# An audio tower on one core: all slot tables of the schedule laid out anew

## The chip, the cores and the metric

The kernel runs on one core of one Trainium2 chip. The time is device time in microseconds (us), from one launch; the kernel before takes 2711.98 us, the median of three runs (2710.95 to 2712.45). The engines of the core are TensorE (PE; PEld is its weight load), VectorE (DVE), ScalarE (ACT), GpSimd (POOL) and SyncE (SP), which here issues every DMA. Each engine works off its own list of instructions in order and waits on semaphores for the others.

## The reference

Each of 32 batches is a signal of 80000 samples and becomes a matrix of 626 frames by 128 features. Cut to what matters:

```python
h = mdct(x)                                   # frames times a windowed cosine table
n = layernorm(h)
# attention 1: four heads of 32; in each row only the 5 largest of 626 scores stay
Q1, K1, V1 = heads(n, Wq1), heads(n, Wk1), heads(n, Wv1)
local = merge(softmax(top5(Q1 @ K1.T / sqrt(32))) @ V1) @ Wo1.T + bo1
# attention 2: all scores stay
Q2, K2, V2 = heads(local, Wq2), heads(local, Wk2), heads(local, Wv2)
glob = merge(softmax(Q2 @ K2.T / sqrt(32)) @ V2) @ Wo2.T + bo2
h = h + layernorm(n + glob) * gamma + beta
# feed-forward: one expert for each pair of batches
a = layernorm2(layernorm(h)) @ attn_w.T + attn_b + layernorm(h)
h = h + gelu((gelu(a @ fc1.T + b1) @ fc2.T + b2) @ next_w.T + next_b)
```

## The kernel before, in words

A batch is held as five tiles of up to 128 rows (626 = 4 x 128 + 114). The program is a software pipeline over batches. Iteration j has two phases, X and Y, of 40 slots each. A slot is a place in the order and no stretch of time. In one iteration TensorE works on the scores of attention 1 of batch j and attention 2 of batch j-1, on the weights of attention 2 of batch j-2, on the feed-forward of batch j-3, and on the input of batches j+1 and j+2. What stands in which slot is written out by hand in tables, and each engine walks through the same tables:

- **S_AT**: 20 score tiles of each attention (lines 594 and 595: 314 and 312 columns, into one of two score buffers). VectorE takes from each the eight largest (attention 1, L827) or the maximum (attention 2, L830), and so frees the buffer. A tile is called S1.k or S2.k here.
- **T_AT**: 25 turned tiles (L610), the scores again, transposed and shifted by a limit for each row: 20 of two 256-column matmuls and 5 of four 114-column ones, called T1.i and T2.i. Each goes into a ring of three PSUM banks; ScalarE takes the exponential into one of six `prob` blocks (L739).
- **M_AT**: VectorE's masks on attention 1's blocks (L877), which keep the weights of the five largest.
- **V_AT**: 15 value blocks (L630 and L634), weights times values and times ones, into `product`; called V1.b and V2.b. **O_AT** copies `product` to `stage` (L749), **I_AT** takes the reciprocals (L889), **D_AT** multiplies (L894, "product" of VectorE).
- **UNITS**: the projections and the rest, which also pass through the ring of three banks: q1, k1, v1, q2, k2, v2 in two parts each, rows1 and rows2 (limits as rows, L664), mdct, turn, turn_n (transposes), wo2, mix, up (eight parts), down, next. A name such as k2.1 is part 1 of k2.
- **JOBS**: VectorE's limits and statistics, and ScalarE's two gelus.

An item of the ring waits until the item three places earlier has left its bank (`place_free`). For the parts of q and k that means twice: ScalarE writes a rounded half (L758), VectorE the rest (L917, `lo`), and only the second frees the bank.

SP's order is fixed by its own code and not by the tables: in each iteration the late limit rows of attention 2, `hxp` and `spill` (640 KB each), twelve transfers of q and k of attention 2 into `stack2` (line 508, 156.5 KB each), early limit rows of attention 1, the next input `xt`, the output, `h_old`, twelve transfers into `stack1`, late limit rows of attention 1, an expert's weights, early limit rows of attention 2. The twelve wait for the fourth `lo` (L917) of their attention; `xt` waits for mdct.1. S1.0 and S2.0 wait for the twelve transfers, T1.0 and T2.0 for the early limit rows, T1.20 and T2.20 for the late ones.

Of the kernel before, what the change touches and what calls it, by code (L numbers as in the profile page):

```python
# [67 lines left out]
class Plan:  # L68
# [12 lines left out]

    UNITS = {
        X: {
            0: [("v2", -2, 1), ("rows2", -2, 0)],
            3: [("next", -4, 1)],
            9: [("turn_n", -3, 0)],
            11: [("mix", -3, 0)],
            13: [("turn_n", -3, 1)],
            14: [("up", -3, 0)],
            15: [("v1", 0, 0), ("q2", -1, 0), ("rows2", -2, 1)],  # L90
            18: [("up", -3, 1)],
            20: [("k2", -1, 0), ("mix", -3, 1)],
            21: [("q2", -1, 1), ("up", -3, 2)],
            22: [("up", -3, 3), ("k2", -1, 1)],
            27: [("up", -3, 4)],
            30: [("up", -3, 5)],
            33: [("up", -3, 6)],
            34: [("v1", 0, 1)],
            37: [("up", -3, 7)],
            38: [("rows1", 0, 0)],  # L100
        },
        Y: {
            6: [("mdct", 2, 0)],
            9: [("turn", 1, 0)],
            10: [("turn", 1, 1)],
            14: [("q1", 1, 0)],
            15: [("wo2", -2, 0)],
            16: [("wo2", -2, 1)],
            20: [("q1", 1, 1)],
            21: [("mdct", 2, 1)],  # L110
            22: [("k1", 1, 0)],
            23: [("k1", 1, 1)],
            26: [("down", -3, 0), ("v2", -1, 0)],
            31: [("down", -3, 1)],
            36: [("rows1", 0, 1)],
            37: [("next", -3, 0)],
        },
    }


    S_AT = (
        (2, 6, 6, 8, 8, 11, 11, 14, 15, 20, 20, 21, 22, 22, 24, 29, 29, 32, 34, 39),
        (0, 1, 3, 5, 8, 8, 11, 11, 18, 18, 22, 22, 23, 24, 26, 27, 29, 34, 34, 40),
    )

    T_AT = (
        (4, 4, 4, 6, 7, 8, 10, 10, 12, 16, 18, 20, 22, 24, 24, 26, 28, 29, 31, 32, 37, 37, 37, 38, 39),
        (3, 4, 10, 11, 11, 14, 15, 16, 18, 19, 19, 23, 24, 24, 26, 30, 32, 32, 34, 37, 42, 42, 42, 42, 44),
    )

    M_AT = (9, 13, 16, 23, 23, 23, 31, 36, 36, 38, 40, 40, 40, 48, 48)

    V_AT = (
        (15, 15, 21, 21, 21, 24, 34, 34, 34, 34, 39, 39, 39, 41, 42),
        (22, 25, 25, 32, 32, 34, 34, 40, 40, 42, 46, 46, 48, 51, 51),
    )

    O_AT = (
        (22, 35, 42),
        (32, 43, 54),  # L140
    )

    I_AT = (
        (25, 33, 34, 34, 46),
        (32, 45, 49, 51, 52),
    )

    D_AT = (
        (33, 35, 48),
        (47, 51, 58),  # L150
    )

    JOBS = {
        X: {
            12: [("limits2", -2, 1)],
            30: [("limits1", 0, 0)],
            39: [("limits1", 0, 1)],
        },
        Y: {
            0: [("gelus", -3, 0)],  # L160
            20: [("stats_hh", -2, 0)],
            29: [("limits2", -1, 0)],
            31: [("stats_h2", -2, 0)],
            37: [("stats_h", 2, 0)],
        },
    }

# [93 lines left out]
def build(nc, xT, mats, cols, rows_in, experts, out):  # L261
# [6 lines left out]
    with ExitStack() as ctx:  # L268
# [524 lines left out]
        def _(dve):  # L793
# [78 lines left out]
            def mask(it, back, b):  # L872

                chunk, j = divmod(b, NT)
                here = prob[0:rows(j), plan.place_in(1, b, BLOCKS, RING), :, 0:CHUNK[chunk][1]]
                exponents(dve, it, back, 1, plan.last_turned(b))
                dve.scalar_tensor_tensor(here, here, KEPT, here, ALU.is_ge, ALU.mult).then_inc(masked, 1)  # L877
# [43 lines left out]
            def body(it):  # L921
                if it.index == -1:
                    prepare()
                for phase in (X, Y):
                    for slot in range(SLOTS):
# [5 lines left out]
                        for back, q, s in plan.t_phase(it, phase, slot):  # L931
                            for b in range(BLOCKS):
                                if plan.T_ATTN[q] == 0 and plan.M_AT[b] == s:
                                    mask(it, back, b)
# [177 lines left out]
```

## Time and profile before

The profiled execution took 2709.97 us; its instructions span 2708.2 us, at a mean granted TensorE clock of 0.973.

| engine | busy us | share of the span |
|---|---|---|
| PE | 2534.9 | 94% |
| PEld | 1909.3 | 71% |
| DVE | 2106.2 | 78% |
| ACT | 1621.3 | 60% |
| POOL | 1186.5 | 44% |

The 40 slices of the page show PE at 9 tenths from the third slice to the last but two, and the granted clock at full speed over the same slices; the fill at the start and the drain at the end are the only places with less. The queue of SP moved 219.53 MB and kept the 16 DMA engines busy for 33.0% of the span. A busy PE is not PE at its peak: a matmul that could not be followed at once can be drawn longer, so that starts are to be compared with starts.

### The profile page before, as it was taken

The page shows a single profiled execution, that of the slowest core. Times are in us where ns is not written, and L with a number is a line of the kernel's source. Part 1 is how long each engine was busy: PE and PEld are TensorE (multiplying, and loading weights), DVE is VectorE, ACT ScalarE, POOL GpSimd, SP SyncE. Part 2 cuts the span into 40 slices and gives each one's busy share as a digit, 9 for nine tenths or more (in the row PEclk, how much of TensorE's full clock was granted, in tenths as well). Part 3 has the DMA queues.
Part 4 walks back from the last instruction along what each step waited for, and adds up shares of the span by engine and source line. Part 5 has one row for each costly group of instructions (what it writes and reads, how often), then busy time and mean ns, then how long its engine had stood idle before and what let it go on. Part 6 is the DMA issues. An engine that isn't in the chain of part 4 may idle for free.

```text
span 2708.2 us, 68538 instructions
## 1 busy us (share of the span) xinstructions
PE 2534.9 (94%) x26322; PEld 1909.3 (71%) x26322; DVE 2106.2 (78%) x3794; ACT 1621.3 (60%) x3134; POOL 1186.5 (44%) x2059
## 2 busy tenths in 40 slices
PE   5799999999999999999999999999999999999985
PEld 4466777777777777777777777777777777777663
DVE  3688888888888888888888888888888888887630
ACT  1355666665666665666666566666656666765643
POOL 3114443455543445554344555434455534444433
PEclk6899999999999999999999999999999999999987
DMA  3323343333334334333323423432342343333121
GB/s 85 73 72 76 78 102 85 78 93 93 82 83 102 77 76 103 85 82 91 94 76 86 102 75 83 99 93 74 88 102 74 83 102 86 77 93 76 41 53 32
DMA packets 111154, 223.90 MB, mean 83 GB/s; under 512 B 18832, under 2 KB 38864, under 8 KB 110800
## 3 DMA queue, kind: packets, MB, share of 16 engines
q1 hardware_dynamic: 110832, 219.53, 33.0%
q8 instruction: 212, 3.47, 0.5%
q14 instruction: 110, 0.90, 0.1%
HBM read 49.22 MB, written 31.23 MB: 30 GB/s over the span
## 4 chain that ended last, share of the span: by engine, by line
PE 71%; DVE 13%; ACT 6%; issue 4%; POOL 4%; SPq 1%; DMA 1%; POOLq 0%; DVEq 0%; ACTq 0%
PE ring L610 15%; PE product L630 12%; PE product L634 10%; PE scores L594 6%; PE ring L697 5%; DVE prob L877 5%; PE ring L701 5%; PE scores L595 5%; DVE most L830 4%; PE ring L672 3%; PE ring L680 3%; POOL hh L1013 2%; DVE stat L906 1%; DVE parts L917 1%; PE ring L690 1%
## 5 line engine op out<-in xcount | busy, mean ns | idle before, releaser
L739 ACT ACTIVATE prob<-ring 128x512 f32<-128x512 f32 (+3 forms) x1600 | 868.8, 590 | 415.9 <-PE ring L610 373.2
L827 DVE MAX8 top<-scores 128x8 f32<-128x626 f32 (+1 forms) x640 | 495.1, 803 | 196.2 <-PE scores L595 191.1
L830 DVE TENSOR_REDUCE most<-scores 128x1 f32<-128x626 f32 (+1 forms) x640 | 490.1, 799 | 125.3 <-PE scores L595 120.4
L630 PE MATMUL product<-prob,val 128*32 128x256 f32 (+1 forms) x7680 | 528.3, 347 | 2.9 <-DVE prob L877 2.4
L634 PE MATMUL product<-prob,ones 128*32 128x256 f32 (+1 forms) x7680 | 516.1, 340 | 0.0
L877 DVE SCALAR_TENSOR_TENSOR prob<-prob 128x1024 f32<-128x1024 f32 (+3 forms) x480 | 476.8, 1026 | 19.1 <-ACT prob L739 19.1
L1049 POOL TENSOR_TENSOR gz<-gz,h_old 128x640 f32<-128x640 f32 x32 | 49.3, 1541 | 851.4 <-ACT gz L770 851.4
L889 DVE RECIPROCAL stage<-stage 128x128 f32<-128x128 f32 (+1 forms) x320 | 290.8, 918 | 120.3 <-ACT stage L749 120.2
L634 PEld LDWEIGHTS product<-prob,ones 128*32 128x32 f32 (+1 forms) x7680 | 239.6, 110 | 110.7 <-issue 0.9
L630 PEld LDWEIGHTS product<-prob,val 128*32 128x32 f32 (+1 forms) x7680 | 195.6, 109 | 154.4 <-issue 24.1
L749 ACT COPY stage<-product 128x512 f32<-128x512 f32 (+1 forms) x192 | 97.3, 507 | 262.9 <-PE product L634 262.9
L610 PE MATMUL ring<-stack1a 104*128 104x256 f32 (+3 forms) x960 | 167.7, 298 | 32.1 <-DVE parts L917 20.1
L610 PE MATMUL ring<-stack1b 104*128 104x256 f32 (+3 forms) x960 | 165.4, 295 | 26.3 <-DVE parts L917 22.5
L610 PE MATMUL ring<-stack2b 104*128 104x256 f32 (+3 forms) x960 | 180.7, 301 | 4.2 <-DMA stack2b<-limit_row 3.6
L697 PE MATMUL ring<-xaT,expert 128*128 128x242 f32 (+1 forms) x512 | 182.5, 439 | 1.0 <-ACT xaT L761 0.8
L610 PE MATMUL ring<-stack2a 104*128 104x256 f32 (+3 forms) x960 | 179.0, 298 | 0.4
L1013 POOL TENSOR_TENSOR hh<-xf,hxp 128x640 f32<-128x640 f32 x32 | 49.6, 1549 | 294.0 <-ACT xf L454 294.0
L610 PEld LDWEIGHTS ring<-stack1a 104*128 104x128 f32 (+1 forms) x960 | 135.6, 191 | 50.7 <-issue 25.6
L610 PEld LDWEIGHTS ring<-stack2b 104*128 104x128 f32 (+1 forms) x960 | 139.0, 190 | 37.6 <-issue 16.2
L610 PEld LDWEIGHTS ring<-stack1b 104*128 104x128 f32 (+1 forms) x960 | 134.7, 190 | 41.9 <-issue 20.8
L610 PEld LDWEIGHTS ring<-stack2a 104*128 104x128 f32 (+1 forms) x960 | 137.9, 189 | 34.2 <-issue 16.7
L701 PE MATMUL ring<-gT,expert 128*128 128x242 f32 (+1 forms) x512 | 151.2, 440 | 3.0 <-ACT gT L767 3.0
(140 smaller groups left out, 5025.9 us busy)
## 6 DMA issues: line engine op xcount, KB each, us to landing
stack1a<-parts SPq DMA_DIRECT2D x192, 156.5 KB, 3.7
stack1b<-parts SPq DMA_DIRECT2D x192, 156.5 KB, 3.7
stack2a<-parts SPq DMA_DIRECT2D x192, 156.5 KB, 3.7
stack2b<-parts SPq DMA_DIRECT2D x192, 156.5 KB, 3.6
spill<-hx SPq DMA_DIRECT2D x32, 640.0 KB, 5.9
hxp<-spill SPq DMA_DIRECT2D x32, 640.0 KB, 4.7
expert<-experts SPq DMA_DIRECT2D x32, 514.5 KB, 3.5
h_old<-h SPq DMA_DIRECT2D x32, 320.0 KB, 3.6
```

What stands on the lines that cost most here:

```text
L594: pe.matmul(scores[0:m, k % 2, S0:S1], q, kk[:, 0:N0], start=True, stop=True)
L595: pe.matmul(scores[0:m, k % 2, S1:S0 + C], q, kk[:, N0:C], start=True, stop=True).then_inc(scores_full, 1)
L610: mm = pe.matmul(ring[0:m, at, x * n_c:(x + 1) * n_c], both[:, 1, h, j * P:j * P + m], both[:, 0, h, lo_c:lo_c + n_c], start=True, stop=True)
L630: pe.matmul(product[h * DK:(h + 1) * DK, 0, 0:n_c], val[a][0:m, j, h * DK:(h + 1) * DK], weights[:, h, :], start=(j == 0), stop=False)
L634: mm = pe.matmul(product[h * DK:(h + 1) * DK, 1, 0:n_c], ones[0:m, :], weights[:, h, :], start=False, stop=(j == NT - 1))
L697: mm = pe.matmul(o[:, 0:n_c], expert[:, k * P:(k + 1) * P], xaT[:, lo_c:lo_c + n_c], start=True, stop=True)
L701: mm = pe.matmul(o[:, 0:n_c], expert[:, HID + k * D:HID + (k + 1) * D], gT[:, k, lo_c:lo_c + n_c], start=(k == 0), stop=(k == KH - 1))
L739: act.activation(prob[0:m, plan.place_in(phase, b, BLOCKS, RING), heads[0]:heads[-1] + 1, 0:n_c], ring[0:m, n % BANKS, 0:len(heads) * n_c] ...
L827: dve.max(top[0:m, k, :], src).then_inc(scores_free, 1)
L830: dve.tensor_reduce(most[0:m, k:k + 1], src, AX.X, ALU.max, negate=True).then_inc(scores_free, 1)
L877: dve.scalar_tensor_tensor(here, here, KEPT, here, ALU.is_ge, ALU.mult).then_inc(masked, 1)
L889: dve.reciprocal(here[:, 1, at:at + size], here[:, 1, at:at + size]).then_inc(inverse_found, 1)
```

## The change

All nine tables get new numbers. No function and no instruction changes; every engine but POOL and SP gets another order of the same instructions (the lists of POOL and SP are the same in both kernels, row for row). The diff, cut to a line or two of each kind:

```diff
     UNITS = {
         X: {
-            0: [("v2", -2, 1), ("rows2", -2, 0)],
-            3: [("next", -4, 1)],
...
+            24: [("rows2", -2, 1)],
+            26: [("q2", -1, 1), ("k2", -1, 1)],
...
+            38: [("rows1", 0, 0), ("up", -3, 7)],
         },
         Y: {
-            36: [("rows1", 0, 1)],
...
+            25: [("mdct", 2, 1), ("k1", 1, 1)],
+            32: [("rows1", 0, 1)],
...
     T_AT = (
-        (4, 4, 4, 6, 7, 8, 10, 10, 12, 16, 18, 20, 22, 24, 24, 26, 28, 29, 31, 32, 37, 37, 37, 38, 39),
...
-    M_AT = (9, 13, 16, 23, 23, 23, 31, 36, 36, 38, 40, 40, 40, 48, 48)
+    M_AT = (11, 15, 18, 21, 26, 28, 32, 32, 32, 33, 33, 37, 37, 43, 45)
...
     I_AT = (
-        (25, 33, 34, 34, 46),
+        (25, 26, 36, 41, 49),
```

Line numbers after the tables are three lower in the changed kernel (L917 is L914 there, and so on).

VectorE, slots X22 of the kernel before: the rests (`lo`, L917) of q2.1 and k2.1, the second of which lets SP send `stack2`.

```order
L827 MAX top<-scores 128x8
L917 SCALAR_TENSOR_TENSOR parts<-ring,fcol,parts 128x242
L827 MAX top<-scores 128x8 x2
L917 SCALAR_TENSOR_TENSOR parts<-ring,fcol,parts 128x242
L827 MAX top<-scores 128x8
L889 RECIPROCAL stage<-stage 128x128
```

VectorE, slots X25 and X26 of the changed kernel: the same two rests.

```order
L824 MAX top<-scores 128x8 x2
L886 RECIPROCAL stage<-stage 128x128 x2
L914 SCALAR_TENSOR_TENSOR parts<-ring,fcol,parts 128x242 x2
L824 MAX top<-scores 128x8 x4
L824 MAX top<-scores 114x8 x3
```

The two rests now stand together behind two maxima and two reciprocals; before, the second stood behind two maxima alone.

VectorE, phase Y of the kernel before, from the maximum of S2.12 to that of S2.13: three masks, then the rest of k1.1 (the `col` one of 242 columns).

```order
L830 TENSOR_REDUCE most<-scores 128x1
L877 SCALAR_TENSOR_TENSOR prob<-prob 128x1024
L877 SCALAR_TENSOR_TENSOR prob<-prob 114x1024
L877 SCALAR_TENSOR_TENSOR prob<-prob 128x1024
L917 SCALAR_TENSOR_TENSOR parts<-ring,col,parts 128x242
```

VectorE, phase Y of the changed kernel, from the mask behind q1's rests to the rest of k1.1.

```order
L874 SCALAR_TENSOR_TENSOR prob<-prob 128x1024
L827 TENSOR_REDUCE most<-scores 128x1
L874 SCALAR_TENSOR_TENSOR prob<-prob 128x1024
L914 SCALAR_TENSOR_TENSOR parts<-ring,col,parts 128x384
L827 TENSOR_REDUCE most<-scores 128x1 x3
L914 SCALAR_TENSOR_TENSOR parts<-ring,col,parts 128x242
```

The masks no longer stand right ahead of k1.1's rest; two of them, with a maximum between, stand ahead of k1.0's (384 columns).

TensorE, end of phase Y and start of phase X before: rows1.1, T1.19 and next, S2.19 and v2.1, rows2.0, two value blocks, S1.0, and then T1.20 (the four-matmul tiles of `stack1`).

```order
L664 MATMUL ring<-ident_r,limit 8x114
L610 MATMUL ring<-stack1a 114x256 x2
L706 MATMUL ring<-mat,yT 128x128 x4
...
L664 MATMUL ring<-ident_r,limit 8x128 x4
...
L594 MATMUL scores<-stack1b 128x314
L595 MATMUL scores<-stack1b 128x312
L610 MATMUL ring<-stack1a 128x114 x16
```

TensorE, the same stretch of the changed kernel, from S2.19: T1.20 and T1.21 stand ahead of three value blocks and of S1.0.

```order
L591 MATMUL scores<-stack2b 114x314
L592 MATMUL scores<-stack2b 114x312
L607 MATMUL ring<-stack1a 114x256 x2
L607 MATMUL ring<-stack1a 128x114 x8
...
L591 MATMUL scores<-stack1b 128x314
L592 MATMUL scores<-stack1b 128x312
L607 MATMUL ring<-stack1a 128x114 x8
```

T1.20 moved ahead of S1.0, while the transfers that S1.0 waits for and the limit rows that T1.20 waits for keep their order on SP.

## Rows read from the trace of the kernel before

**Rows 1.** Windows, the steady stretch: us, busy of each engine, clock, DMA share, GB/s.

```profile
447.00:2432.60 1985.60, 1927.24 (x20552) 1463.16 (x20550) 1644.62 (x2951) 1267.93 (x2452) 931.00 (x1600) 1.00 0.36 87
```

**Rows 2.** Waits of PE over the span: us in total, times, longest.

```profile
PE ring L610 <- DVE parts L917: 42.7, 44, 1.4
...
PE ring L610 <- DMA stack2b<-limit_row: 3.6, 1, 3.6
```

**Rows 3.** Timeline of PE, one iteration: start, us, what, idle before and its end.

```profile
1439.05 1.30 PE L610 MATMUL ring<-stack2a 104*128 104x256 f32 x6
...
1481.85 0.31 PE L594 MATMUL scores<-stack2b 96*128 96x314 f32 x1
...
1486.35 1.15 PE L684 MATMUL ring<-mat,attnT 128*128 128x128 f32 x8
1488.14 0.48 PE L610 MATMUL ring<-stack1a 104*128 104x256 f32 x2 [0.65 <-ACT xf L454]
...
1490.35 0.68 PE L672 MATMUL ring<-x1T,mat 128*128 128x242 f32 x2 [0.23 <-ACT prob L739]
...
1497.48 0.41 PE L594 MATMUL scores<-stack2b 96*128 96x314 f32 x1
...
1499.11 0.47 PE L610 MATMUL ring<-stack1a 104*128 104x256 f32 x2 [1.07 <-DVE parts L917]
```

**Rows 4.** Timeline of DVE, the masks ahead of k1.1's rest.

```profile
1495.10 3.48 DVE L877 SCALAR_TENSOR_TENSOR prob<-prob 128x1024 f32<-128x1024 f32 x3
```

**Rows 5.** Timeline of PE where nothing waits, from S1.13 to S2.0.

```profile
1461.04 0.31 PE L594 MATMUL scores<-stack1a 96*128 96x314 f32 x1
...
1461.34 0.40 PE L610 MATMUL ring<-stack2a 104*128 104x256 f32 x2
1461.57 0.81 PE L697 MATMUL ring<-xaT,expert 128*128 128x384 f32 x2
1462.22 0.57 PE L672 MATMUL ring<-attnT,wf 128*128 128x242 f32 x2
...
1468.62 0.64 PE L630 MATMUL product<-prob,val 128*32 128x256 f32 x8
...
1472.21 1.55 PE L610 MATMUL ring<-stack2a 104*128 104x114 f32 x12
...
1476.78 0.41 PE L594 MATMUL scores<-stack2b 96*128 96x314 f32 x1
```

**Rows 6.** Timeline of DVE, from S1.12's maximum to k2.1's rest.

```profile
1461.36 1.53 DVE L827 MAX8 top<-scores 128x8 f32<-128x626 f32 x2 [3.06 <-PE scores L595]
1463.39 0.47 DVE L917 SCALAR_TENSOR_TENSOR parts<-ring,fcol,parts 128x242 fp32r<-128x242 f32 x1 [0.50 <-ACT parts L758]
```

**Rows 7.** Groups of DVE in the steady stretch by form: busy us, mean ns.

```profile
L889 DVE RECIPROCAL stage<-stage 128x128 f32<-128x128 f32 x200 | 184.7, 934 | 59.2 <-ACT stage L749 59.2
L894 DVE TENSOR_TENSOR attnT<-stage 128x256 f32<-128x256 f32 x100 | 53.2, 532 | 2.6
L894 DVE TENSOR_TENSOR attnT<-stage 128x114 f32<-128x114 f32 x50 | 34.4, 689 | 0.0
L906 DVE BATCH_NORM_STATS2 stat<-hh 128x6 f32<-128x128 f32 x125 | 26.7, 281 | 9.4 <-POOL hh L1013 9.4
```

**Rows 8.** Timeline of SP's queue: start, us of issuing, what.

```profile
84.38 7.69 SPq L508 DMA_DIRECT2D stack1b<-parts  x12
...
1463.95 8.86 SPq L508 DMA_DIRECT2D stack2b<-parts  x12
...
1491.63 0.33 SPq L538 DMA_DIRECT2D xt<-xT  x1
...
1493.04 0.55 SPq L547 DMA_DIRECT2D h_old<-h  x1
```

**Rows 9.** Timeline of PE in the fill: S1.0 waits for its twelve transfers.

```profile
95.86 0.63 PE L594 MATMUL scores<-stack1b 96*128 96x314 f32 x1 [2.87 <-DMA stack1b<-parts]
```

**Rows 10.** Timeline of ACT, two exponentials behind the gelus.

```profile
1481.91 1.08 ACT L739 ACTIVATE prob<-ring 128x512 f32<-128x512 f32 x2
```

More of the change, by code:

```diff
@@ L83 @@
         X: {
-            0: [("v2", -2, 1), ("rows2", -2, 0)],
-            3: [("next", -4, 1)],
[L86 to L90, printed above, removed]
-            18: [("up", -3, 1)],
[L92 to L100, printed above, removed]
-        },
-        Y: {
[L103 to L114, printed above, removed]
-            36: [("rows1", 0, 1)],
-            37: [("next", -3, 0)],
+            5: [("v2", -2, 1)],
+            6: [("turn_n", -3, 0)],
+            11: [("turn_n", -3, 1)],
+            13: [("mix", -3, 0)],
+            14: [("v1", 0, 0)],
+            15: [("up", -3, 0), ("q2", -1, 0)],
+            18: [("up", -3, 1)],
+            21: [("up", -3, 2), ("k2", -1, 0)],
+            24: [("rows2", -2, 1)],
+            26: [("q2", -1, 1), ("k2", -1, 1)],
+            28: [("mix", -3, 1)],
+            30: [("up", -3, 3)],
+            31: [("v1", 0, 1)],
+            32: [("up", -3, 4)],
+            33: [("up", -3, 5), ("up", -3, 6)],
+            38: [("rows1", 0, 0), ("up", -3, 7)],
+        },
+        Y: {
+            1: [("mdct", 2, 0)],
+            7: [("wo2", -2, 0)],
+            11: [("wo2", -2, 1)],
+            14: [("turn", 1, 0), ("turn", 1, 1)],
+            17: [("q1", 1, 0), ("q1", 1, 1)],
+            18: [("down", -3, 0)],
+            22: [("k1", 1, 0), ("down", -3, 1)],
+            25: [("mdct", 2, 1), ("k1", 1, 1)],
+            32: [("rows1", 0, 1)],
+            34: [("v2", -1, 0)],
+            35: [("rows2", -1, 0)],
+            36: [("next", -3, 0), ("next", -3, 1)],
         },
@@ L121 @@
     S_AT = (
-        (2, 6, 6, 8, 8, 11, 11, 14, 15, 20, 20, 21, 22, 22, 24, 29, 29, 32, 34, 39),
-        (0, 1, 3, 5, 8, 8, 11, 11, 18, 18, 22, 22, 23, 24, 26, 27, 29, 34, 34, 40),
+        (2, 4, 5, 6, 9, 11, 15, 17, 17, 19, 25, 25, 27, 29, 31, 32, 33, 34, 34, 35),
+        (0, 1, 2, 4, 5, 6, 7, 10, 12, 15, 17, 21, 23, 23, 25, 26, 26, 33, 34, 39),
     )
     T_AT = (
-        (4, 4, 4, 6, 7, 8, 10, 10, 12, 16, 18, 20, 22, 24, 24, 26, 28, 29, 31, 32, 37, 37, 37, 38, 39),
-        (3, 4, 10, 11, 11, 14, 15, 16, 18, 19, 19, 23, 24, 24, 26, 30, 32, 32, 34, 37, 42, 42, 42, 42, 44),
+        (2, 2, 3, 3, 3, 4, 6, 6, 11, 14, 15, 17, 18, 21, 22, 23, 25, 32, 33, 34, 34, 34, 36, 39, 39),
+        (2, 5, 7, 8, 11, 11, 13, 17, 22, 23, 23, 25, 26, 28, 28, 29, 31, 33, 38, 39, 40, 40, 42, 42, 42),
     )
-    M_AT = (9, 13, 16, 23, 23, 23, 31, 36, 36, 38, 40, 40, 40, 48, 48)
+    M_AT = (11, 15, 18, 21, 26, 28, 32, 32, 32, 33, 33, 37, 37, 43, 45)
     V_AT = (
-        (15, 15, 21, 21, 21, 24, 34, 34, 34, 34, 39, 39, 39, 41, 42),
-        (22, 25, 25, 32, 32, 34, 34, 40, 40, 42, 46, 46, 48, 51, 51),
+        (13, 17, 17, 23, 23, 26, 26, 37, 37, 37, 43, 43, 45, 45, 46),
+        (28, 28, 28, 31, 31, 37, 37, 41, 41, 41, 42, 42, 45, 49, 49),
     )
     O_AT = (
-        (22, 35, 42),
-        (32, 43, 54),
+        (24, 37, 44),
+        (32, 41, 49),
     )
     I_AT = (
-        (25, 33, 34, 34, 46),
-        (32, 45, 49, 51, 52),
+        (25, 26, 36, 41, 49),
+        (35, 39, 47, 50, 54),
     )
     D_AT = (
-        (33, 35, 48),
-        (47, 51, 58),
+        (39, 43, 51),
+        (47, 50, 60),
     )
@@ L154 @@
         X: {
-            12: [("limits2", -2, 1)],
-            30: [("limits1", 0, 0)],
-            39: [("limits1", 0, 1)],
+            9: [("limits2", -2, 1)],
+            34: [("limits1", 0, 0)],
+            36: [("limits1", 0, 1)],
         },
@@ L160 @@
             0: [("gelus", -3, 0)],
-            20: [("stats_hh", -2, 0)],
+            15: [("stats_hh", -2, 0)],
             29: [("limits2", -1, 0)],
-            31: [("stats_h2", -2, 0)],
-            37: [("stats_h", 2, 0)],
+            32: [("stats_h2", -2, 0)],
+            33: [("stats_h", 2, 0)],
         },
```

## The prediction, made before the changed kernel ran

> **What bounds the kernel now.** I read the windows first, then the waits of TensorE, then the timelines of single places. The windows [rows 1] show the steady stretch: 1985.60 us hold 25 iterations of 79.42 us, the granted clock is 1.00 throughout, and TensorE is busy for 1927.24 us of them. VectorE comes next with 1644.62 us. So TensorE bounds, at 2.3 us of visible idle time an iteration, and since its instructions are the same after the change, only its waits can differ. A waiting matmul is often drawn long and not as idle time, so I compare starts with starts. Where nothing waits, a score tile takes .30 us (1461.04 to 1461.34), a 256-column turned tile .23, a part of `up` .65 [rows 5]. The list of waits [rows 2] names what TensorE waits for most that this change can touch: VectorE's rests at L917 (42.7 us in 44 times). The chain of the steady part is therefore TensorE's own order plus a few waits for the ring of three banks.
>
> **The waits that the new order takes away.** All are read from one iteration [rows 3]; each is the distance of two starts less the same work at its clean price.
> - T1.14 stands behind S2.14 and needs the bank of k1.1. From 1497.48 to 1499.11 there pass 1.63 us, where a score tile followed by a turned tile takes .41 (the row's own length): 1.22 lost. Its cause is on VectorE: three masks of 3.48 us together [rows 4] ahead of k1.1's rest.
> - T1.7 behind wo2.0: 1486.35 to 1488.14 is 1.79. Clean, four 128-column parts take about .87 (a third of `up`'s .65 [rows 5] each), so .92 is lost; the profile draws .65 of it as idle.
> - q1.1 at 1490.35 waits .23 for an exponential.
> - Between the gelus and wo2.0: from S2.5 at 1481.85 to wo2.0 at 1486.35 are 4.50 us. The work between is three score tiles (.90), five turned tiles (1.20), two turns (about .55) and q1.0 (.65), 3.30 in all, so 1.20 is lost to exponentials queued behind ScalarE's gelus, at .54 us each [rows 10].
> - T2.0 to T2.2 at 1439.05 take 1.30 as a group; three at .30 are .90: .40 lost.
>
> That is 1.22 + .92 + .23 + 1.20 + .40 = 3.97 us an iteration. Wherever it goes, something else is late next, and this is what I price now.
>
> **What takes their place on the ring.** The gelus stand where they stood, and T1.1 to T1.5, wo2 and the turns still follow them. Value blocks V2.10 to V2.14 now lie between and need no exponential, but the exponentials remain behind the gelus. Bounds: .5 (the value blocks cover the rest) to 1.20 (as before); I take .95, nearer to the row. K1.0's rest now stands behind two masks and a maximum: two thirds of 3.48 [rows 4] and half of 1.53 [rows 6], 3.09 against 3.48 before, so T1.10 waits up to 1.22 - .39 = .83, and T1.14, which still needs an exponential of its group, perhaps .12 more. Bounds 0 and 1.22; I take .95. The turned tiles of attention 2 at the start of X now stand in two groups: 0 to .40, I take .25. Together 2.15.
>
> **The new wait at S2.0 (call it d).** S2.0 needs the twelve `stack2` transfers, and SP sends them when k2.1's rest is through. Before, k2.1 starts at 1462.22 [rows 5], VectorE waits .50 for ScalarE's half, does the rest at 1463.39 [rows 6], and SP starts at 1463.95 [rows 8], 1.73 after k2.1. Now two maxima, two reciprocals and q2.1's rest stand ahead. The reciprocals take 2 x .934 [rows 7] = 1.87; they fill the .50 of waiting, and q2.1's rest adds about .40: 1.73 + 1.87 - .50 + .40 = 3.50. From the first issue to TensorE's start on the last tile's arrival the fill shows 84.38 to 95.86, 11.48 [rows 8, 9], where S1.0 really waits (2.87). In the steady part S2.0 starts 12.83 after the first issue (1463.95 to 1476.78 [rows 5, 8]), with its data there by then, so 12.83 is an upper bound. TensorE needs from k2.1 to S2.0 before 14.56 (1462.22 to 1476.78 [rows 5]). In the new order this stretch has two score tiles more (+.60), four turned tiles fewer (-.95), three narrow value blocks fewer (about -1.3: the four wide ones from 1468.62 to 1472.21 take .90 each [rows 5], these have under half the columns), one part of `up` with another item's neighbours (+.30) and mix.1 (about +.85): 14.1. So d is 3.50 + 11.48 - 14.1 = .9 to 3.50 + 12.83 - 14.1 = 2.2. A further reason lies on the side of the upper end: rows2.1 moved from X15 to X24, and SP sends `hxp` and `spill`, 640 KB each, right behind it, so these now run beside the twelve. I take the middle, 1.5.
>
> **The new wait at T1.20 (call it e).** T1.20 needs the late limit rows of attention 1, which SP issues behind the twelve `stack1` transfers. Before, T1.20 stood behind S1.0, which waits for the twelve anyway. Now it stands ahead of it. In the new order mdct.1 and k1.1 stand side by side. SP first sends `xt` (1491.63, right behind mdct.1, which follows q1.1's 1490.35 by .5), then the output and `h_old` until 1493.59 [rows 8], about 2.7 after mdct.1's start. The twelve follow at +2.8 and take 7.69 to issue [rows 8], so the limit rows are issued at +10.6. TensorE's own work from mdct.1 to T1.20, added up from the clean prices, is about 13.7. If the limit rows pass the bytes of the twelve, they are there in time and e is 0. If they come last, they land at 2.8 + 11.48 = 14.3 to 2.8 + 12.83 = 15.6, and e is .6 to 1.9. I take .95, the middle of 0 to 1.9.
> By the Trainium skill ("DMA: Bandwidth & Descriptors", section "Queues, rings and completion order") each DMA engine takes the descriptors of one ring in the order in which they were put there; all of SP's transfers are on one queue, so by that rule e is .6 to 1.9 and the sum some 9 us longer, without it e is 0 and the sum some 28 us shorter. No run here shows the landing of limit rows behind the twelve.
>
> **The drain.** At the end of the run T2.0 once waits 3.6 us for limit rows [rows 2]. Rows2.0 moves from X00 to Y35, ahead by several us: -3 us, once.
>
> **The products.** VectorE's products of 114 columns take 689 ns on average and those of 256 columns 532 [rows 7], which can't be their work alone; at 532 x 114 / 256 = 237 the narrow ones would save .45 each, and the wide ones perhaps .1. With two narrow and four wide in an iteration (50 and 100 in 25) that is 1.3 us of VectorE's time. It hides behind TensorE: VectorE waits elsewhere, for scores 3.06 at one place [rows 6]. I count it at nothing; the cost if the cover is missing is a rival below.
>
> **The sum.** Lost an iteration after: 2.15 + 1.5 + .95 = 4.60; before 3.97: +.63. Over 30 iterations (25 steady ones and some five at the ends that hold most of the same waits) +19, drain -3: +16. The profiled execution took 2709.97, so 2726; the median of the runs shown, 2711.98, is 2 above it: 2728.
>
> **Rivals.**
> - *The transfers keep up (the other side).* d at its lower end .9 and e 0: 2.15 + .9 = 3.05 against 3.97, -.92 x 30 - 3 = -31: 2681. For it: 11.48 is a measured landing, and limit rows are small. Against it: `hxp` and `spill` at the same time. It decides from d + e = 1.8 downwards: below that the kernel is faster.
> - *Both wait in full.* d 2.2, e 1.9: 2.15 + 4.1 = 6.25, +2.28 x 30 - 3 = +65: 2777. For it: three transfers of one queue in a row; against it: a wait of TensorE gives the ring and VectorE time to catch up, so the 2.15 shrinks.
> - *VectorE's time is on the path after all.* The masks and products that stood beside GpSimd's additions give back 1.3 us, and this arrives at TensorE through the rests and maxima: 30 x 1.3 = 39, against the +16 of the transfers: 2689. For it: L917 leads the waits [rows 2]. Against it: the three masks of 3.48 are 1.16 each [rows 4] and hold no excess that I can see; only the products do.
> By the Trainium skill ("SBUF — State Buffer", section "SBUF: two separate sides") a port pair that VectorE and GpSimd share is held for a whole instruction, also by a VectorE operation with two SBUF inputs against a GpSimd operation that reads SBUF. The products of 689 ns agree with it; the masks of 1.16 us, beside which no wide addition stood, say nothing.
> - *Nothing to tell apart.* d + e near 1.8: what the ring gives, the transfers take: 2712.
>
> **How the numbers follow.** Forecast .37 (its own range 2718 to 2745), both in full .13, transfers keep up .27, VectorE on the path .06, nothing to tell apart .17. Changes under .2% (5.4 us) can't be told from none by a measurement of this kernel. Faster .33, same .17, slower .50. The range from 2678 to 2762 leaves about one in ten on either side.
>
> **What would show it.** Scores waiting for DMA at S2.0: .9 to 2.2 an iteration shows d; none, the first rival. T1.20 waiting for `limit_row`: e. The wait of the ring for VectorE's rests should fall from 42.7 to near 25 and no stretch like 1497.48 to 1499.11 should remain. The narrow products should fall below .4 us. The steady stretch of 25 iterations should be 1985.6 + 16 long. The prediction is wrong if TensorE's period falls while S2.0 and T1.20 do wait: then the ring held more than I found.

## The result: 7.6% slower, and the profile after

The changed kernel takes 2913.91 us, the median of four runs (2910.95 to 2930.8), against 2711.47 us for the kernel before on the same chip; the ratio is 1.076, with a 95% interval from 1.0719 to 1.0801. The forecast was 2728 us, with a range from 2678 to 2762. The direction was right and the size was not: +202 us and not +16. The profiled execution took 2914.42 us.

The windows of the changed kernel, to set beside [rows 1]; here the window holds exactly 20 iterations (columns: window, its length, busy time of PE, PEld, DVE, ACT and POOL with instruction counts, granted clock, DMA share, GB/s).

```profile
504.81:2241.60 1736.79, 1615.58 (x16440) 1225.00 (x16441) 1324.59 (x2360) 1027.30 (x1960) 734.93 (x1282) 0.96 0.35 80
```

1736.79 / 20 = 86.84 us an iteration, where [rows 1] gave 79.42: 7.4 us more. The granted clock, 1.00 before, is .96. VectorE's work hardly grew (1324.59 / 20 = 66.2 us an iteration against 1644.62 / 25 = 65.8). So nearly all of this is time in which engines wait, plus time at a lower clock.

The waits of the changed kernel (us in total, times, longest):

```profile
POOL h L1018 <- DMA h_old<-h: 121.4, 26, 6.4
...
DVE stat L903 <- POOL h L1018: 86.7, 27, 10.0
...
PE scores L591 <- DMA stack2b<-parts: 32.8, 16, 3.2
PE scores L591 <- DMA stack2a<-parts: 32.5, 16, 4.9
...
PE ring L607 <- DMA stack1a<-limit_row: 28.4, 15, 3.5
PE ring L607 <- DMA stack1b<-limit_row: 27.4, 14, 2.9
...
PE ring L607 <- DVE parts L914: 2.9, 7, 1.9
...
PE ring L607 <- DMA stack2b<-limit_row: 2.5, 1, 2.5
```

The last line but one answers to the first of [rows 2]: VectorE's rests cost the ring 42.7 us before and 2.9 now. That part of the change did what it should. The four lines of PE above it are the two forecast waits, d at S2.0 and e at T1.20, in nearly every iteration. The first two lines are a wait that the prediction did not price: GpSimd waits for `h_old`, and VectorE's statistics wait for GpSimd.

One passage from phase Y into phase X, TensorE's timeline (start, us, what, idle before and what ended it):

```profile
1281.15 0.49 PE L607 MATMUL ring<-stack1a 104*114 104x256 f32 x2
1282.73 0.40 PE L591 MATMUL scores<-stack2b 96*114 96x314 f32 x1 [1.09 <-DVE most L827]
...
1283.11 0.40 PE L607 MATMUL ring<-stack1a 104*114 104x256 f32 x2
1285.17 1.16 PE L607 MATMUL ring<-stack1a 104*128 104x114 f32 x8 [1.67 <-DMA stack1a<-limit_row]
1286.26 1.08 PE L627 MATMUL product<-prob,val 128*32 128x256 f32 x8
...
1289.58 0.61 PE L627 MATMUL product<-prob,val 114*32 114x256 f32 x8
```

T1.18 to S2.19 takes 1.58 us, T1.19 to T1.20 2.06, where .33 and .24 would be clean. Then the value blocks V1.7 and V1.8: the eight matmuls of a row take 1.08 us, while the same eight of V1.9 take .61, as in [rows 5] (.64). The same stretch in the windows, TensorE alone (window, length, busy, clock, DMA share, GB/s), shows why:

```profile
1282.00:1284.00 2.00, 0.78 (x4) 1.00 1.06 207
1284.00:1286.00 2.00, 0.83 (x8) 1.00 0.65 139
1286.00:1288.00 2.00, 2.00 (x23) 0.52 0.06 16
1288.00:1290.00 2.00, 2.00 (x28) 0.63 0.00 0
1290.00:1292.00 2.00, 2.00 (x25) 1.00 0.00 0
```

TensorE was busy for 1.61 of 4 us, and right behind that the granted clock falls to its lower level (.5 of full speed, 1.2 GHz and not 2.4); from 1290 on it is back at 1.00. While TensorE waits, the DMA share is 1 at first (1.06, then .65): the 16 DMA engines are full.

What they are full of shows SP's queue in phase Y of the same iteration (start, us of issuing):

```profile
1268.85 0.33 SPq L535 DMA_DIRECT2D xt<-xT  x1
1269.29 0.40 SPq L540 DMA_DIRECT2D out<-gz  x1
1269.74 0.40 SPq L541 DMA_DIRECT2D out<-gz  x1
1270.25 0.55 SPq L544 DMA_DIRECT2D h_old<-h  x1
1270.90 8.19 SPq L505 DMA_DIRECT2D stack1b<-parts  x12
1279.21 0.80 SPq L513 DMA_DIRECT2D stack1a<-limit_row  x1
```

Before [rows 8], 5.5 us lay between the end of `h_old`'s issue (1493.04 + .55) and the first of the twelve (1499.05, shown below with the run "before, mdct.1 late"); now it is .1 us. GpSimd and VectorE in the same iteration:

```profile
1275.90 1.55 POOL L1018 TENSOR_TENSOR h<-xf,hxp 128x640 f32<-128x640 f32 x1 [5.19 <-DMA h_old<-h]
```

```profile
1277.49 1.06 DVE L903 BATCH_NORM_STATS2 stat<-h 128x6 f32<-128x128 f32 x5 [3.32 <-POOL h L1018]
1278.47 3.49 DVE L874 SCALAR_TENSOR_TENSOR prob<-prob 128x1024 f32<-128x1024 f32 x3
1281.88 0.80 DVE L827 TENSOR_REDUCE most<-scores 114x1 f32<-114x626 f32 x1
```

VectorE stands for 3.32 us in front of the statistics; behind them are three masks and the maximum that S2.19 needs, and so S2.19 is late too.

Averages over the 20 iterations, start to start, give the sum of the loss: S2.0 2.61 - .45 = 2.16 us; T1.20 2.27 - .24 = 2.03; S2.19 1.20 - .33 = .87; matmuls at the lower clock behind these waits (mdct.0 2.51 - 1.70 = .81, V1.7 to V1.9 1.46, T1.20 and T1.21 .37) 2.64. That is 7.70, more than the 7.41 by which the iteration grew: by this sum the new order without them would be faster than the old one.

One loss stands outside this sum: from S1.7 to S1.8 there pass 1.01 us on average, .37 in the kernel before. S1.8 waits for a maximum, and VectorE is late with it because short instructions ahead of it became long. VectorE, GpSimd and TensorE in one iteration:

```profile
956.16 1.26 DVE L865 CAST limit<-most 128x4 fp32r<-128x4 f32 x1
957.46 1.47 DVE L867 TENSOR_TENSOR limit<-most,limit 128x4 fp32r<-128x4 f32 x1
```

```profile
955.86 1.54 POOL L1001 TENSOR_TENSOR hx<-hraw,row 128x640 f32<-128x640 f32 x1
957.36 1.55 POOL L1005 TENSOR_TENSOR hx<-x,row 128x640 f32<-128x640 f32 x1
```

```profile
962.47 0.41 PE L591 MATMUL scores<-stack1b 96*128 96x314 f32 x1 [0.74 <-DVE top L824]
```

VectorE's two limits of four columns end with GpSimd's two additions of 640 columns. Where no such addition stands beside them, they take at most .4 us each. In 11 of the 20 iterations these limits, or once a product of 256 columns, fell beside an addition, and S1.7 took .78 to 1.44 us; in the other nine it took .58. In the kernel before, the limits stood beside none.

The products answer to [rows 7]:

```profile
L891 DVE TENSOR_TENSOR attnT<-stage 128x256 f32<-128x256 f32 x101 | 49.6, 492 | 0.9
...
L891 DVE TENSOR_TENSOR attnT<-stage 128x114 f32<-128x114 f32 x50 | 13.2, 264 | 0.0
```

The narrow ones fell from 689 to 264 ns, the wide ones from 532 to 492. That is 1.0 us of VectorE's time in an iteration, but the limits just shown took 1.1 us more (842 and 664 ns on average over the steady stretch, 220 and 163 before).

### The profile page after: what moved, and what is told of

It reads as the page before. It is cut to its first block, busy times and chain, and to the rows that moved or that the text cites. A ratio compares the mean times of both kernels' runs of the same rounds, so it can differ in the third digit from the quotient of the medians.

```text
span 2912.6 us, 68449 instructions
## 1 busy us (share of the span) xinstructions
PE 2633.3 (90%) x26322; PEld 1986.0 (68%) x26322; DVE 2127.1 (73%) x3794; ACT 1639.5 (56%) x3134; POOL 1177.1 (40%) x2059
## 4 chain that ended last, share of the span: by engine, by line
PE 43%; DVE 18%; SPq 17%; DMA 11%; issue 6%; ACT 2%; POOL 2%; POOLq 0%; DVEq 0%; ACTq 0%
SPq L505 15%; PE ring L607 9%; PE product L627 8%; PE product L631 7%; PE scores L591 5%; DVE most L827 4%; DVE top L824 3%; PE scores L592 3%; DVE stage L886 3%; PE ring L647 3%; DVE prob L874 3%; DMA stack2b<-parts 3%; DMA stack2a<-parts 3%; DMA stack1a<-limit_row 3%; DMA stack1b<-limit_row 2%
## 5 line engine op out<-in xcount | busy, mean ns | idle before, releaser
L874 DVE SCALAR_TENSOR_TENSOR prob<-prob 128x1024 f32<-128x1024 f32 (+3 forms) x480 | 501.1, 1061 | 158.8 <-ACT prob L736 158.8
L827 DVE TENSOR_REDUCE most<-scores 128x1 f32<-128x626 f32 (+1 forms) x640 | 500.3, 803 | 152.2 <-PE scores L592 145.9
L627 PE MATMUL product<-prob,val 128*32 128x256 f32 (+1 forms) x7680 | 554.4, 362 | 1.4 <-DVE prob L874 0.6
L631 PE MATMUL product<-prob,ones 128*32 128x256 f32 (+1 forms) x7680 | 538.5, 353 | 0.0
L607 PE MATMUL ring<-stack1a 104*128 104x256 f32 (+3 forms) x960 | 176.8, 298 | 34.4 <-DMA stack1a<-limit_row 28.4
L607 PE MATMUL ring<-stack1b 104*128 104x256 f32 (+3 forms) x960 | 175.1, 295 | 30.9 <-DMA stack1b<-limit_row 27.4
L961 POOL TENSOR_TENSOR part<-stat 128x5 f32<-128x5 f32 x96 | 100.9, 1051 | 219.1 <-DVE stat L903 219.1
L607 PEld LDWEIGHTS ring<-stack1a 104*128 104x128 f32 (+1 forms) x960 | 144.9, 198 | 59.2 <-DMA stack1a<-limit_row 31.9
L591 PE MATMUL scores<-stack2b 96*128 96x314 f32 (+1 forms) x320 | 128.5, 405 | 50.2 <-DMA stack2b<-parts 32.8
L591 PE MATMUL scores<-stack2a 96*128 96x314 f32 (+1 forms) x320 | 126.1, 397 | 47.1 <-DMA stack2a<-parts 32.5
## 6 DMA issues: line engine op xcount, KB each, us to landing
stack1a<-parts SPq DMA_DIRECT2D x192, 156.5 KB, 4.4
stack1b<-parts SPq DMA_DIRECT2D x192, 156.5 KB, 4.3
stack2a<-parts SPq DMA_DIRECT2D x192, 156.5 KB, 4.5
stack2b<-parts SPq DMA_DIRECT2D x192, 156.5 KB, 4.9
```

Source lines behind the costliest of these rows:

```text
L591: pe.matmul(scores[0:m, k % 2, S0:S1], q, kk[:, 0:N0], start=True, stop=True)
L607: mm = pe.matmul(ring[0:m, at, x * n_c:(x + 1) * n_c], both[:, 1, h, j * P:j * P + m], both[:, 0, h, lo_c:lo_c + n_c], start=True, stop=True)
L627: pe.matmul(product[h * DK:(h + 1) * DK, 0, 0:n_c], val[a][0:m, j, h * DK:(h + 1) * DK], weights[:, h, :], start=(j == 0), stop=False)
L631: mm = pe.matmul(product[h * DK:(h + 1) * DK, 1, 0:n_c], ones[0:m, :], weights[:, h, :], start=False, stop=(j == NT - 1))
L827: dve.tensor_reduce(most[0:m, k:k + 1], src, AX.X, ALU.max, negate=True).then_inc(scores_free, 1)
L961: pool.tensor_tensor(total_, means[0], means[1], ALU.add).then_inc(step, 1)
```

## The experiments

Theory A: the loss is the waits for transfers that are late, the statistics behind them, and the lower clock behind each longer wait. Theory B: the new order itself is slow, and where one wait is taken away another appears. Theories C to G concern single steps; each is stated in the expectation of its run. "An iteration" is always the mean of 20.

| kernel | us (median) | against before, 95% interval | an iteration, us |
|---|---|---|---|
| before | 2711.47 | | 79.43 |
| after | 2913.91 | 1.0719 to 1.0801 | 86.84 |
| reciprocals later | 2898.24 | 1.0632 to 1.0745 | 85.53 |
| rows2.1 early | 2869.66 | 1.0551 to 1.0613 | 85.00 |
| limit rows first | 2809.96 | 1.0331 to 1.0395 | 82.83 |
| h_old first | 2806.39 | 1.0318 to 1.0381 | 82.71 |
| matmuls in the waits | 2842.48 | 1.0461 to 1.0503 | 84.46 |
| all four | 2715.35 | 1.0004 to 1.0023 | 79.25 |
| mended | 2681.96 | .9869 to .9902 | 78.34 |
| before, mdct.1 late | 2795.49 | 1.0287 to 1.0330 | 82.58 |
| rows2.1 early, h_old first | 2737.17 | 1.0081 to 1.0111 | 79.97 |
| mended, limit rows last | 2715.44 | 1.0007 to 1.0029 | 79.43 |
| mended, T1.5 later | 2693.38 | .9917 to .9950 | 78.86 |

### The wait at S2.0: late issue or crowded transfers?

Reciprocals later:

```diff
-        (25, 26, 36, 41, 49),
+        (27, 27, 36, 41, 49),
```

> The changed kernel with one edit: the two reciprocals that stand ahead of k2.1's rest on VectorE go behind it (slot 27). Theory A (the waits for transfers and the fall of the clock behind them are the loss): SP starts the twelve stack2 transfers some 1.5 us after k2.1 and not 3.3, the wait at S2.0 falls from 2.2 us an iteration to about .4, mdct.0 behind it no longer runs at the lower clock (.8 us an iteration): -2.6 us x 30, about 2836 us. Theory B (the new order itself is slow and the waits only show it elsewhere): the time stays within 25 us of 2914. Theory C (the landing is set by hxp and spill beside the twelve, not by the issue): the wait falls by less than 1 us, about 2880.

Measured: 2898.24 us. SP's first issue moved from 3.32 us behind k2.1 to 1.94 on average, near to what was expected, but the last of the twelve landed 14.53 us behind the first issue, and not 13.27 as in the changed kernel: 1.94 + 14.53 = 16.47 us behind k2.1 against 16.59. What was gained at the issue was given back at the landing. S2.0's wait fell to .93 us because TensorE came later. The edit cost something itself, which I had not seen: the two reciprocals now stand ahead of the maximum of S1.13.

```profile
1224.15 1.75 DVE L886 RECIPROCAL stage<-stage 128x128 f32<-128x128 f32 x2
1225.81 1.46 DVE L824 MAX8 top<-scores 128x8 f32<-128x626 f32 x2
```

```profile
1226.62 0.41 PE L591 MATMUL scores<-stack1a 96*128 96x314 f32 x1 [1.05 <-DVE top L824]
```

S1.15 waits 1.05 us for a buffer, and from v1.1 to S1.15 there pass 1.15 us more than in the changed kernel, on average. Theory A as I had stated it falls on its "the issue is late" half; C remains. The time decides nothing here: there are two runs, 2885.52 and 2910.97 us, and their median lies within the 25 us that theory B allowed.

Rows2.1 early:

```diff
+            15: [("up", -3, 0), ("q2", -1, 0), ("rows2", -2, 1)],
...
-            24: [("rows2", -2, 1)],
```

> The changed kernel with one edit: rows2.1 at X15, where it stood before the change, so that hxp and spill (640 KB each) are sent some 8 us ahead of the twelve stack2 transfers and not right ahead of them. The issue of the twelve stays 3.3 us behind k2.1. Theory C (hxp and spill beside the twelve delay the landing): last landing 11.8 us behind the first issue and not 13.4, S2.0's wait falls from 2.2 us an iteration to .6, the low clock behind it goes: -2.4 us x 30, about 2842. Theory A without contention (the issue alone is late): the wait stays above 1.8 us, 2900 to 2925.

Measured: 2869.66 us, and what was expected of the landing: 11.94 us on average behind the first issue (11.57 to 12.52) and not 13.27. The issue is unchanged. S2.0's wait fell from 2.16 to .87 us, and mdct.0 behind it ran at full speed. The gain of 1.84 us an iteration is smaller than forecast (2.4) because T1.20's own wait and the lower clock behind it grew by some .6. So of d's 2.16 us, 1.3 are `hxp` and `spill` beside the twelve.

### The waits at S2.19 and T1.20: who is late?

H_old first:

```diff
-                if plan.has(it, 3):
-                    computed(sp, it, 2, "mdct", 1)
-                    sp.sem_inc(passed, 1)
-                    sp.dma_start(xt[:], xT[it.index + 3]).then_inc(x_in, 16)
                 if plan.has(it, -4):
...
                     sp.dma_start(h2_old[:], h2[:]).then_inc(h2_kept, 16)
+                if plan.has(it, 3):
+                    computed(sp, it, 2, "mdct", 1)
+                    sp.sem_inc(passed, 1)
+                    sp.dma_start(xt[:], xT[it.index + 3]).then_inc(x_in, 16)
```

> The changed kernel with SP's order altered: output and h_old are sent before xt, so they no longer wait for mdct.1. Theory A with the waits independent of one another: VectorE's statistics no longer wait 3.3 us for GpSimd's h, S2.19's wait of .9 us goes, the twelve have less beside them and T1.20 waits about 1 less: -2 us x 30, about 2855. Theory D (S2.19 and T1.20 wait in a row for the same landing, which is fixed by mdct.1): S2.19's wait goes, but T1.20's grows by as much; only less traffic beside the twelve counts: 2880 to 2914.

Measured: 2806.39 us, the largest single gain, and more than either theory gave. The waits of this kernel:

```profile
DVE stat L903 <- POOL h L1018: 15.2, 3, 10.0
...
PE ring L607 <- DMA stack1a<-limit_row: 12.3, 12, 2.6
...
PE ring L607 <- DMA stack1b<-limit_row: 7.8, 8, 2.0
```

GpSimd no longer waits for `h_old`, VectorE's statistics wait 15.2 and not 86.7 us, S2.19 is on time, and T1.20's wait fell from 55.8 to 20.1 us instead of growing by what S2.19 gave back: theory D falls. The twelve land 12.56 us behind their first issue and no longer 14.35. V1.7 to V1.9 ran at the lower clock in 3 of the 20 iterations and not in 16 (V1.7 and V1.8 take 1.01 and .98 on average, clean .89 and .86). Some .4 of the 4.1 us gained an iteration are the step from S1.7 to S1.8, where the limits now mostly miss GpSimd's additions.

Limit rows first:

```diff
-                if plan.has(it, 1):
-                    send_stack(it, 0, 1)
                 if plan.has(it, 0):
                     send_limits(it, 0, 1, 0)
+                if plan.has(it, 1):
+                    send_stack(it, 0, 1)
...
-            32: [("rows1", 0, 1)],
+            18: [("down", -3, 0), ("rows1", 0, 1)],
```

> The changed kernel with one thing altered: rows1.1 stands behind down.0 (slot Y18, before Y32) and SP sends its limit rows ahead of the twelve stack1 transfers instead of behind them. Theory A: T1.20's wait of 1.8 us an iteration goes and with it the low clock over V1.7 to V1.9 (about 1.7); S1.0 may now wait up to .5 for the twelve: -3.1 to -3.6 us x 30, about 2810. Theory B: the wait moves to S1.0 in full, within 30 us of 2914.

Measured: 2809.96 us. T1.20 does not wait, S1.0 behind it doesn't either, and V1.7 to V1.9 run at full speed. GpSimd still waits 106.1 us for `h_old`. So the place of the limit rows behind the twelve makes T1.20 wait: the same bytes ahead of them are there in time. Rows1.1 moved too, but its old place did not hold the limit rows up: in the changed kernel they are issued right behind the twelve (1270.90 + 8.19, then 1279.21). Again some .4 of the 4.0 us gained an iteration are the step from S1.7 to S1.8. In the changed kernel T1.20 starts at 1285.17, 6.0 us behind the issue of its limit rows at 1279.21, and 14.3 behind the first issue of the twelve, which land 14.35 behind it on average. The trace has no landing of the limit rows; over the 20 iterations T1.20 starts between 1.8 us before and .3 us after the last of the twelve has landed. So the limit rows come about when the last of the twelve do. By the Trainium skill ("DMA: Bandwidth & Descriptors", section "Queues, rings and completion order") each DMA engine takes the descriptors of one ring in order; the trace agrees with that rule, and of e's two cases it was the one with it.

Before, mdct.1 late:

```diff
-            21: [("mdct", 2, 1)],
...
-            26: [("down", -3, 0), ("v2", -1, 0)],
+            26: [("mdct", 2, 1), ("down", -3, 0), ("v2", -1, 0)],
```

> The kernel before the change with one entry of its tables moved: mdct.1 from Y21 to Y26, ahead of down.0. SP's xt waits for it, and behind xt stand the output, h_old and the twelve stack1 transfers. Theory A (mdct.1's place carries the loss of phase Y): h_old leaves 8 us later, GpSimd and VectorE wait for it, S1.0 waits about 1.5 us for the twelve and the clock falls behind it: 2755 to 2860. Theory B: the old order has slack enough: within 10 us of 2712.

Measured: 2795.49 us, from one entry in the old tables. Its waits:

```profile
POOL h L1020 <- DMA h_old<-h: 82.7, 26, 5.0
...
DVE stat L905 <- POOL h L1020: 66.2, 26, 10.0
...
PE scores L593 <- DMA stack1a<-parts: 19.7, 11, 12.8
```

The first does not stand among the waits of the kernel before, and of the second there are two cases with 11.5 us. Of the third, 12.8 us are one wait in the fill, which the kernel before has too; in the steady part S1.0 comes .62 us later behind V1.8 than before, and not the 1.5 expected. The lower clock is granted for 54.6 us between 447 and 2400 us, before never. So the place of mdct.1, which lets SP send `xt` and all that stands behind it, is enough to bring the same kind of loss into phase Y of the old order: 3.15 us an iteration. Not all of it is broken down, and the edit also puts mdct.1 behind k1.0 and k1.1 in the ring, which this run does not separate. The twelve land 13.77 us behind their first issue here, in the kernel before 11.74. For comparison the twelve of the kernel before, 5.5 us behind the `h_old` of [rows 8]:

```profile
1499.05 8.34 SPq L508 DMA_DIRECT2D stack1b<-parts  x12
```

### The clock

Matmuls in the waits:

```diff
+                if k == 0 and phase == 1:
+                    for _ in range(2):
+                        pe.matmul(scores[:, 0, 0:384], wq2, mat[:, 0:3, :]..., start=True, stop=True)
                 if k == 0:
                     pe.wait_ge(stacked[phase], ...)
```

and the same into the ring ahead of T1.20's wait. So that the added matmuls come between, the waits for a free score buffer and a free bank now stand ahead of the waits for DMA.

> The changed kernel with work added: ahead of TensorE's waits for DMA at S2.0 and at T1.20 stand two matmuls of 384 columns each (about 1.3 us), whose results are overwritten. They fill most of the 2.2 and 1.8 us in which TensorE waits there. Theory A (the waits' idle time brings the clock down): the granted clock in the steady part stays at 1.00, mdct.0 takes 1.7 us and V1.7 and V1.8 .9, the iteration is 2 to 2.7 us shorter although work was added: 2835 to 2860. Theory E (the clock falls for another reason): the low stretches stay and the time is 2914 or more.

Measured: 2842.48 us, with 2.6 us of matmuls more in an iteration. TensorE at S2.0 in this kernel:

```profile
1209.10 1.51 PE L587 MATMUL scores<-mat 128*128 128x384 f32 x4
1211.40 0.41 PE L594 MATMUL scores<-stack2b 96*128 96x314 f32 x1 [0.80 <-DMA stack2b<-parts]
...
1212.09 1.95 PE L653 MATMUL ring<-mat,xt 128*128 128x128 f32 x16
1213.79 0.39 PE L594 MATMUL scores<-stack2b 96*128 96x314 f32 x1
```

The data come no earlier, but mdct.0 takes 1.70 us to the next matmul (1212.09 to 1213.79) where the changed kernel took 2.51 on average. Between 447 and 2400 us the lower clock is granted for 23.9 us in all, against 153.6 in the changed kernel. The clock falls because TensorE idles. The iteration is 2.4 us shorter with more work in it; 2.1 of that are the matmuls behind the two waits, over a quarter of the loss, and .2 the step from S1.7 to S1.8.

### Taken together, and a better kernel

All four: the edits reciprocals later, rows2.1 early, limit rows first and h_old first in one.

> The changed kernel with four things altered: the two reciprocals behind k2.1's rest; rows2.1 at X15 as before, so that hxp and spill are sent well ahead of stack2; late limit rows of attention 1 ahead of the stack1 transfers (rows1.1 at Y18); h_old and output ahead of xt. Theory A: the waits for transfers (2.2, 1.8 and .9 us) and the low clock (about 2.7) go, the iteration falls from 86.8 to about 78 us: 2640 to 2665 us, faster than before the change. Theory B: other waits take their place and the time stays over 2712 us.

Measured: 2715.35 us, 50 us above what theory A gave and over the 2712 of theory B: another wait has taken their place. One by one the four edits gained 11.3 us an iteration, together 7.6, as they shorten the same waits. The waits for transfers are gone (apart from two at the start, of 12.6 and 6.6 us, no line of TensorE's waits for DMA is above 3.3 us in the whole run) and the clock is never at the lower level between 447 and 2400 us, but S1.15 waits 1.2 us in each iteration for the reciprocals at slot 27. The next kernel has them at slot 36, behind the last maximum of phase X:

```diff
-        (27, 27, 36, 41, 49),
+        (36, 36, 36, 41, 49),
```

> The kernel of all four edits, but with the two reciprocals at slot 36, behind the last maximum of attention 1, instead of slot 27, where the maximum of S1.13 stood behind them and TensorE lost 1.20 us between v1.1 and S1.15 in every iteration. Theory A: that 1.20 goes and nothing takes its place, the iteration is about 78.05 us against 79.43 of the kernel before the change: 2712 - 1.38 x 30, about 2671 us. Theory B: two reciprocals more at the end of phase X hold S2.0's maximum or the product that wo2 needs: over 2700.

Measured: 2681.96 us, 1.1% less than the kernel before the change (ratio .9886, .9869 to .9902): a small gain, but its interval lies clear of 1. Its windows:

```profile
476.21:2043.11 1566.90, 1550.81 (x16442) 1183.36 (x16441) 1310.26 (x2360) 1019.02 (x1961) 750.38 (x1281) 1.00 0.36 89
```

78.34 us an iteration, .3 more than forecast; 1.09 less than before the change. Theory B falls: with two places of SP's order and four entries of the tables altered, the new order is faster than the kernel before. The old tables were not run with SP's new order. In the steady stretch of the kernel before no wait of TensorE's is listed for a transfer, so there was little to gain; that is argued and not shown.

Two edits alone (rows2.1 early, h_old first):

> The changed kernel with two edits alone: rows2.1 at X15 as before the change, and SP's h_old and output ahead of xt. The two reciprocals stay ahead of k2.1's rest and the limit rows of attention 1 behind the twelve stack1 transfers. Theory A (lateness from contention was the larger part, and waits under about 1 us do not bring the clock down, as mdct.0 showed at full speed in the run with rows2.1 early): S2.0 waits about .8, T1.20 about .5, the clock stays at 1.00: 79.0 to 79.4 us an iteration, 2698 to 2712 us. Theory F (any wait of that size brings the clock down): 2740 or more.

Measured: 2737.17 us. The waits are .91 us at S2.0 and .50 at T1.20, as forecast; the lower clock is down to 20.5 us between 447 and 2400 us. The time lies nearer to theory F (2740 or more) than to A, but the trace speaks against F: behind 35 of the 40 waits at these two places the clock stayed up, and the five others were single waits of 1.2 to 2.0 us. So A was too low: mdct.0, T1.20, V1.7 and V1.8 together still take .4 us an iteration more than in the mended kernel. That, and a mended iteration that is itself .3 longer than I had taken as the base, makes 79.97 of the 79.0 to 79.4.

Mended, but limit rows last (rows1.1 at Y32 and SP's order as in the changed kernel):

> The mended kernel, but with the limit rows of attention 1 behind the twelve stack1 transfers and rows1.1 at Y32, as in the changed kernel. Theory A (with h_old ahead of xt the twelve land 12.5 us behind their first issue, and the limit rows with them): T1.20 waits about .4 an iteration: 2690 to 2698. Theory G (the limit rows need not wait for the twelve): as mended, 2682.

Measured: 2715.44 us: G falls, and A's size was too small. T1.20 waits .70 us on average, and T1.20 and V1.7 to V1.9 behind it take .43 more, at the lower clock in some iterations: 1.1 us together.

Mended, T1.5 one slot later:

> The mended kernel with T1.5 at slot 12 instead of 11, so that wo2.1 comes ahead of it and no longer needs the bank of T1.3, whose exponential stands behind the gelus. In the mended kernel T1.5 to wo2.1 takes 1.03 us where .23 would be clean. Theory A: .5 to .8 us an iteration go: 2660 to 2668. Rival (ScalarE is late as a whole behind the gelus, the wait moves to T1.5 or T1.6): 2678 to 2685.

Measured: 2693.38 us, slower than mended. Wo2.1 starts 53.20 us behind T1.20 on average, where it started 53.18 behind it; T1.4 in front of it now takes 1.34 us and T1.5 follows. It is not the bank of T1.3 that wo2.1 waits for. The profile names an exponential as the releaser; which of the waits of wo2.1 that stands for I did not settle.

## Why the prediction was wrong, step by step

- **The ring.** Forecast: 3.97 us of waits go, 2.15 come, a gain of 1.8. Where the transfers do not disturb (mended against before) the gain is 1.09, as far as that kernel, which differs in more than the transfers, stands for it. The waits for VectorE's rests went further than said, from 42.7 to 2.9 us and not to near 25. Right in sign, too large by .7.
- **d at S2.0.** Forecast 1.5 with bounds .9 to 2.2; 2.16 was measured. The issue was right (3.50 said, 3.32 measured). The step that failed is the landing, taken from runs of rows in which little ran beside the twelve (11.48 to 12.83): with `hxp` and `spill` right ahead it was 13.27. I had named this and still took the middle. So the mechanism was right, and of the sum's terms the landing was mis-sized.
- **e at T1.20.** Forecast .95 with bounds 0 to 1.9; 2.03 was measured, above the upper bound. Two errors. The order of the queue holds, so the lower case was none; and the twelve landed 14.35 us behind their first issue, as `xt`, the output and `h_old` went out just ahead of them. I had counted those only for the time that they take to issue, .3 to .55 us each, and not for the 946.5 KB that the twelve then stand behind.
- **`h_old`, not priced at all.** I followed mdct.1 through SP's queue as far as the twelve and the limit rows and passed by `h_old`, though GpSimd waits for it with VectorE's statistics and masks behind. With S2.19 it cost .87 us directly; the run with h_old first brought 4.1 us an iteration, since it also brings the twelve and the limit rows earlier (1.36 at T1.20) and with that the clock back (1.6 from T1.20 to V1.9).
- **The clock, not priced.** I took each wait at its own length. Behind S2.0 and T1.20 TensorE ran at the lower clock, 2.64 us an iteration. This is the largest part of why the rival "both wait in full" (2777) lay 137 us too low, though its two waits, 4.1, came out as 4.19; the .87 at S2.19 and the .64 at S1.8 are further parts.
- **The drain.** -3 us said; T2.0 waits 2.5 us and not 3.6, so -1.1.
- **The products.** As said: they became shorter (1.0 us of VectorE's time in an iteration: 2 x .425 + 4 x .04), and that was no gain. But the step that counted this at nothing missed that other instructions of VectorE can come to stand beside GpSimd's additions: the limits took 1.1 us more, and on the way to S1.8 that did reach TensorE. The rule of the Trainium skill ("SBUF — State Buffer", section "SBUF: two separate sides") agrees with the narrow product's times: 264 ns in the changed kernel, where no addition of 640 columns stands beside it; between 447 and 2400 us of the kernel before, 268 on average for the 25 apart from one and 1115 for the 24 beside one.

## What to carry to other kernels

When an instruction is moved that lets a queue of transfers go on, price every transfer in that queue twice: by when it is issued, and by the bytes that are sent just ahead of it, up to each engine that waits for one of them. A small transfer behind large ones is as late as they are, so send what is needed first. A wait of two microseconds on a full TensorE cost more than its length here: look at the granted clock behind it. When slots move, look also at which of VectorE's instructions now run beside GpSimd's long ones.

## What the runs showed of the hardware that I had not expected

- In the changed kernel S2.0 waited 2.16 and T1.20 2.03 us on average (single waits .2 to 3.7), and the matmuls behind ran at the lower clock in 13 and 16 of 20 iterations (153.6 us in all). With two edits alone the averages were .91 and .50 us, and it was five of 40, behind single waits of 1.2 to 2.0 us (20.5 us in all). Matmuls with no use of 1.3 us inside each such wait brought 153.6 down to 23.9 us and gave back 2.4 us an iteration.
- A VectorE instruction of four columns took 1.26 and 1.47 us beside a GpSimd addition of 640 columns, and at most .4 us apart from one.
- Twelve transfers of 156.5 KB land 11.7 to 12.0 us behind the first issue when no large transfer was sent right ahead, 13.3 behind two transfers of 640 KB and 14.4 behind four smaller ones of together some 950 KB. Issued 1.4 us earlier into full engines (reciprocals later) they landed .1 us earlier.
